# A graph layer with routed experts: the gate stage in 14 equal batches, slot blocks of 492 columns and two sets of expert weights

## The diff under test

The slot block is a quarter of the capacity, rounded up: 4 tiles of 123 slots, 492 columns, in place of 512; zeroing, slot loads and turns go by 123 partitions. The gate goes in 14 batches of 7 tiles, with six row buffers of 7 tiles in place of three of 14, and x buffers of 7 tiles; its weights, its bias and the first x are loaded at the end of the edge stage. The experts have raw buffers of their own for w1 and w2, and two sets of split weights; the loads and splits for the next expert are made in blocks 1 to 3 of the present one.

```diff
-        self.block = 512
-        self.blocks = ceil_div(self.capacity, self.block)
+        self.blocks = ceil_div(self.capacity, 4 * P)
+        self.slot_tile = ceil_div(self.capacity, 4 * self.blocks)
+        self.block = 4 * self.slot_tile
...
 # edges
-                    sp.dma_start(D["buf"][ds(c * 2 * P - 6 * P, 2 * P), :].rearrange("(p k) n -> p k n", k=2), zeros[:])\
+                    sp.dma_start(D["buf"][ds(c * 2 * ZP - 6 * ZP, 2 * ZP), :].rearrange("(p k) n -> p k n", k=2), zeros[0:ZP])\
...
+            sp.dma_start(T["gate_x_first"][:], x[0:first, :].rearrange("(t p) n -> p t n", p=P)).then_inc(gate_loaded, 16)
+            sp.dma_start(T["gate_w"][:], gate_w.rearrange("(k p) e -> p k e", p=P)).then_inc(gate_loaded, 16)
+            sp.dma_start(T["gate_b"][:], gate_b.rearrange("(a b e) -> a b e", a=1, b=1).to_broadcast([P, 2 * z.turn, z.experts]))\
+              .then_inc(gate_loaded, 16)
             sp.wait_ge(zeroed, 16 * ZC)
+            sp.wait_ge(gate_loaded, 48)
...
 # route
-    TR, XR, RR = 3, 4, 3
-    sizes = [U] + [2 * U] * ((NT - 2 * U) // (2 * U)) + [U]
+    TR, XR, RR = 3, 4, 6
+    sizes = [U] * (NT // U)
...
-        xb = [sb(f"gate_x{i}", [P, 2 * U, z.dim]) for i in range(2)]
-        rows = [sb(f"slot_row{i}", [P, 2 * U, R]) for i in range(RR)]
+        xb = [sb(f"gate_x{i}", [P, U, z.dim]) for i in range(2)]
+        rows = [sb(f"slot_row{i}", [P, U, R]) for i in range(RR)]
...
-                for u in range(max(k, more)):
-                    if u < k:
-                        copy(firsts[b] + u)
+                for u in range(k):
                     if u < more:
                         relu(b + 1, u)
-                    if u == k // 2 and b > 0:
+                    copy(firsts[b] + u)
+                    if u == 2 and b > 0:
                         exps(b - 1)
...
-                    if b > 0 and u == k // 3:
+                    if b > 0 and u == 2:
                         choose(b - 1)
-                    if b > 0 and u == k - 2:
+                    if b > 0 and u == 5:
                         give_slots(b - 1)
...
-                    if b > 0 and u == sizes[b] // 2 + 1:
+                    if b > 0 and u == 3:
                         count(b - 1)
...
 # experts
-        w_raw = sb("w_raw", [P, K1 * z.hidden])
-        w1_high, w1_low = sb("w1_high", [P, K1, z.hidden]), sb("w1_low", [P, K1, z.hidden])
+        w1s, w2s = sb("w1_raw", [P, K1, z.hidden]), sb("w2_raw", [P, K2, z.dim])
+        w1_highs, w1_lows = ([sb(f"w1_{n}{i}", [P, K1, z.hidden]) for i in range(2)] for n in ("high", "low"))
...
-        xs = [sb(f"slot_rows{b}", [P, TB, R]) for b in range(NB)]
+        xs = [sb(f"slot_rows{b}", [PR, TB, R]) for b in range(NB)]
...
-                if b == 1:
-                    load_w2(m, i)
+                if b == 1 and not (last_pair(m) and i == 1):
+                    load_w1(*next_expert(m, i))
+                if b == 2 and not (last_pair(m) and i == 1):
+                    load_w2(*next_expert(m, i))
...
+            load_w1(0, 0, True)
+            load_w2(0, 0, True)
...
-                    if b == 0 and f == 1:
-                        split_w2(m, i, first and i == 0)
+                    if b == 0 and f == 1 and first and i == 0:
+                        split_w2(0, 0, True)
+                    if b == 2 and f == 1 and not (last_pair(m) and i == 1):
+                        split_w1(*next_expert(m, i))
+                    if b == 3 and f == 1 and not (last_pair(m) and i == 1):
+                        split_w2(*next_expert(m, i))
...
-                    if b == NB - 1:
-                        split_w1(*following(m, i, b)[0:2], False)
```

More of the change, by code:

```diff
@@ L536, in in_threes, with edges @@
         group(numbered(max(a, b), end))
-def edges(nc, z, edge_attr, T, D, acc):
+def edges(nc, z, edge_attr, x, gate_w, gate_b, T, D, acc):
     C, G, W, DC = z.chunks, CHUNK_STEPS, z.row, z.dot_chunks
@@ L593, in edges @@
         zeros_set, zeroed, acc_zeroed = sem("zeros_set"), sem("zeroed"), sem("acc_zeroed")
+        gate_loaded = sem("gate_loaded")
         zeros = sb("zeros", [P, 2, z.slot_row])
-        ZC = z.experts * z.slots // (2 * P)
-        assert z.experts * z.slots == ZC * 2 * P and 3 + ZC < DC - 1
+        ZP = z.slot_tile
+        ZC = z.experts * z.slots // (2 * ZP)
+        assert z.experts * z.slots == ZC * 2 * ZP and 3 + ZC < DC - 1
         ZW = z.dim
@@ L686, in _ @@
             in_threes(sp, DC, C, without_edges)
+            first = z.turn * P
+            sp.dma_start(T["gate_x_first"][:], x[0:first, :].rearrange("(t p) n -> p t n", p=P)).then_inc(gate_loaded, 16)
+            sp.dma_start(T["gate_w"][:], gate_w.rearrange("(k p) e -> p k e", p=P)).then_inc(gate_loaded, 16)
+            sp.dma_start(T["gate_b"][:], gate_b.rearrange("(a b e) -> a b e", a=1, b=1).to_broadcast([P, 2 * z.turn, z.experts]))\
+              .then_inc(gate_loaded, 16)
             sp.wait_ge(zeroed, 16 * ZC)
+            sp.wait_ge(gate_loaded, 48)
         @block.vector
@@ L1046, in route @@
         sem = z.semaphore
[L1047 to L1048 removed]
+        xb = [sb(f"gate_x{i}", [P, U, z.dim]) for i in range(2)]
+        x_of = lambda b: T["gate_x_first"] if b == 0 else xb[b % 2]
+        rows = [sb(f"slot_row{i}", [P, U, R]) for i in range(RR)]
         slot = [sb(f"slot_of{i}", [P, 2 * U], I32) for i in range(RR)]
@@ L1052, in route @@
         std = sb("gate_std", [P, 2 * U])
-        gw, gb = sb("gate_weights", [P, K, E]), sb("gate_bias", [P, 2 * U, E])
+        gw, gb = T["gate_w"], T["gate_b"]
         gwc = sb("gate_centred", [P, K, E])
@@ L1067, in route @@
         psC, psG = ps("route_ps"), ps("gate_mean_ps")
-        w_loaded, w_summed, w_centred, inv_ready = map(sem, ("gate_w_loaded", "gate_w_summed", "gate_w_centred", "inv_ready"))
+        w_summed, w_centred, inv_ready = map(sem, ("gate_w_summed", "gate_w_centred", "inv_ready"))
         x_loaded = [sem(f"gate_x_loaded{i}") for i in range(2)]
+        x_loads = lambda b: 16 * (len(range(2 - b % 2, b + 1, 2)) + (b == last))
         sent = [sem(f"rows_sent{i}") for i in range(RR)]
@@ L1087, in load @@
                 full = sizes[b] - (b == last)
-                if b >= 2:
+                if b >= 3:
                     sp.wait_ge(x1_ready, end(b - 2))
@@ L1104, in store @@
                       .then_inc(stored[b % RR], 16)
-            load(0)
-            sp.dma_start(gw[:], gate_w.rearrange("(k p) e -> p k e", p=P)).then_inc(w_loaded, 16)
-            sp.dma_start(gb[:], gate_b.rearrange("(a b e) -> a b e", a=1, b=1).to_broadcast([P, 2 * U, E])).then_inc(w_loaded, 16)
             load(1)
+            load(2)
             for b in range(NB):
                 store(b)
-                if b + 2 < NB:
+                if 2 < b + 2 < NB:
                     load(b + 2)
@@ L1153, in _ @@
                 more = sizes[b + 1] if b < last else 0
-                for u in range(max(k, more)):
-                    if u < k:
-                        copy(firsts[b] + u)
+                for u in range(k):
                     if u < more:
                         relu(b + 1, u)
-                    if u == k // 2 and b > 0:
+                    copy(firsts[b] + u)
+                    if u == 2 and b > 0:
                         exps(b - 1)
                 deviations(b)
+                for u in range(k, more):
+                    relu(b + 1, u)
             exps(last)
@@ L1173, in add @@
             def add(b, u):
-                if u == 0:
-                    v.wait_ge(x_loaded[b % 2], 16 * uses(b, 2) + 16 * (b == last))
+                if u == 0 and b > 0:
+                    v.wait_ge(x_loaded[b % 2], x_loads(b))
                 v.wait_ge(relu_ready, firsts[b] + u + 1)
                 row = rows[b % RR][:, u, 0:z.dim]
-                nc.vector.tensor_tensor(row, row, xb[b % 2][:, u, :], ALU.add).then_inc(x1_ready, 1)
+                nc.vector.tensor_tensor(row, row, x_of(b)[:, u, :], ALU.add).then_inc(x1_ready, 1)
             def statistics(b, u):
@@ L1334, in experts @@
 def experts(nc, z, w1, b1, w2, b2, T, D, out):
-    E, NB, K1, K2, TB = z.experts, z.blocks, z.k1, z.k2, z.block // P
+    E, NB, K1, K2, TB, PR = z.experts, z.blocks, z.k1, z.k2, 4, z.slot_tile
     HR, RAW, M, R = 4, 3, 2, z.slot_row
@@ L1349, in experts @@
         assert K1 * z.hidden == K2 * z.dim and NB == 4 and z.dim == M * P
-        w_raw = sb("w_raw", [P, K1 * z.hidden])
-        w1s, w2s = (w_raw[:].rearrange("p (k n) -> p k n", k=k) for k in (K1, K2))
-        w1_high, w1_low = sb("w1_high", [P, K1, z.hidden]), sb("w1_low", [P, K1, z.hidden])
-        w2_high, w2_low = sb("w2_high", [P, K2, z.dim]), sb("w2_low", [P, K2, z.dim])
+        w1s, w2s = sb("w1_raw", [P, K1, z.hidden]), sb("w2_raw", [P, K2, z.dim])
+        w1_highs, w1_lows = ([sb(f"w1_{n}{i}", [P, K1, z.hidden]) for i in range(2)] for n in ("high", "low"))
```

(102 more changed lines are left out.)

1 line of the change is left out of this document (removed).

## The computation

```python
x = x + gnn(layernorm(x), edges)     # attention over the edges, segment sums, relu
h = layernorm(x)
probs = softmax(h @ gate_w + gate_b);  idx = argmax(probs)
pos = cumsum(one_hot(idx)) of its own expert - 1;  kept = pos < C      # C = ceil(1.25 * 12500 / 8) = 1954
buf[idx, pos] = h                                          # E x C x 256
y = relu(buf @ w1 + b1) @ w2 + b2                          # per expert
x = x + nan_to_num(y[idx, pos] * prob * kept)
```

## Where the time went without the edit

| | us |
|---|---|
| median of 3 runs (lowest to highest) | 3395.47 (3394.56 to 3400.73) |
| profiled execution, its own time | 3392.97 |
| its span in the trace | 3391.2 |
| TensorE busy over the span | 2555.5 |
| VectorE busy | 2092.4 |
| ScalarE busy | 1904.2 |
| GpSimd busy | 1865.6 |
| 2350.3 to 2550.7, first to last scatter of the gate: TensorE, VectorE, ScalarE, GpSimd busy | 106.73, 87.73, 77.47, 99.63 of 200.4 |
| 2576.4 to 3391.2, the expert stage from its first product: TensorE, VectorE, ScalarE busy | 779.25, 491.56, 439.14 of 814.8 |

### One profiled run, no edit

One profiled execution on the slowest core, in us unless ns is written; L12 is line 12 of the kernel. 1 busy time (PEld: TensorE's weight loads), 2 busy tenths in 40 slices (PEclk: granted clock), 3 DMA queues, 4 the chain that ended last, 5 costly groups with the idle time before them and its releaser, 6 DMA issues. The chain is left out here.

```text
span 3391.2 us, 56543 instructions
## 1 busy us (share of the span) xinstructions
PE 2555.5 (75%) x9027; PEld 1715.9 (51%) x9027; DVE 2092.4 (62%) x9574; ACT 1904.2 (56%) x4921; POOL 1865.6 (55%) x1944
## 2 busy tenths in 40 slices
PE   6836777777777777777776777765556999999998
PEld 5723343434434444344433343435555777877776
DVE  6556666666666666666666666654533665666664
ACT  3546565655656656565565656655433555555554
POOL 4067777777777777777777777760551112111121
PEclk9957777676777776776677767875557999999999
DMA  6666666665666666665555655433532212112110
GB/s 189 184 186 170 169 173 172 174 173 169 169 173 180 170 169 171 168 181 157 157 156 160 163 160 156 109 94 121 194 116 74 62 45 63 56 55 70 62 43 14
DMA packets 423706, 460.17 MB, mean 136 GB/s; under 512 B 71719, under 2 KB 353754, under 8 KB 423447
## 3 DMA queue, kind: packets, MB, share of 16 engines
q0 software_dynamic: 91344, 243.87, 26.1%
q1 hardware_dynamic: 305123, 187.58, 18.9%
q10 hardware_dynamic: 26980, 26.23, 2.5%
HBM read 389.00 MB, written 77.70 MB: 138 GB/s over the span
## 5 line engine op out<-in xcount | busy, mean ns | idle before, releaser
L613 POOL DMA_INDIRECT gathered<-node_rows,chunk_src x1664 | 1590.4, 956 | 607.2 <-issue 462.7
L1004 PE MATMUL sums<-gathered,onehot 128*128 128x257 f32 x3328 | 1422.8, 555 | 470.5 <-DVE node_sums L855 202.1
L1004 PEld LDWEIGHTS sums<-gathered,onehot 128*128 128x128 f32 x3328 | 762.6, 263 | 947.0 <-issue 401.6
L934 ACT ACTIVATE onehot<-dist,prob,neg_prob 128x128 f32<-128x128 f32 x1664 | 806.0, 484 | 505.8 <-PE sums L1004 499.1
L855 DVE TENSOR_TENSOR node_sums<-sums,node_sums 128x257 f32 x1560 | 648.5, 416 | 67.8 <-DVE node_sums L855 35.8
L923 ACT ACTIVATE dist<-iota,neg_pos 128x128 f32<-128x128 f32 x1664 | 643.6, 387 | 8.2 <-issue 8.1
L1667 POOL DMA_INDIRECT out<-slot_out,slot_rows x128 | 140.6, 1098 | 697.0 <-DVE slot_out L1627 665.3
L703 DVE CUSTOM_DVE_ANT_0 edge_rows<-edge_rows,we_attn 128x128 f32<-128x128 f32 x1568 | 433.3, 282 | 6.2 <-DMA edge_rows<-in_edge_attr 6.1
L1573 DVE TENSOR_TENSOR h_low<-h_raw,h_high 128x512 fp32r<-128x512 f32 x256 | 175.6, 690 | 299.4 <-ACT h_high L1540 299.4
L852 DVE SCALAR_TENSOR_TENSOR node_sums<-node_sums,factor,sums 128x257 f32 x104 | 50.2, 482 | 416.9 <-PE sums L1004 228.1
L1537 ACT ACTIVATE h_raw<-exp_psH,b1s 128x512 f32<-128x512 f32 x256 | 178.5, 697 | 148.0 <-PE exp_psH L1472 135.3
(11 more groups left out here) (218 smaller groups left out, 3054.1 us busy)
## 6 DMA issues: line engine op xcount, KB each, us to landing
edge_rows<-in_edge_attr SPq DMA_DIRECT2D x195, 512.0 KB
gathered<-node_rows,chunk_src POOLq DMA_INDIRECT x1664
expert_rows<-zeros SPq DMA_DIRECT2D x64, 260.0 KB
slot_rows<-expert_rows SPq DMA_DIRECT2D x32, 520.0 KB, 3.7
w_raw<-in_L_ffn_w SPq DMA_DIRECT2D x16, 1024.0 KB, 5.9
node_rows<-node_row ACTq DMA_DIRECT2D x13, 903.0 KB, 7.2
node_x<-in_x ACTq DMA_DIRECT2D x13, 896.0 KB, 6.5
gate_x<-in_x SPq DMA_DIRECT2D x6, 1792.0 KB, 15.4
```

The lines of the kernel that those rows point to most:

```text
L613: pool.indirect_dma_start(rows[i][:, g, 0:W], None, D["table"][:, :], bass.IndirectOffsetOnAxis(idx[i][:, g:g + 1], 0)).then_inc(gathered[ ...
L934: nc.scalar.activation(onehot[:, g % RING, :], dist[:, g % RING, :], ACT.Relu, scale=neg_prob[i][:, g:g + 1], bias=prob[i][:, g:g + 1]).th ...
L1004: nc.tensor.matmul(sums[g % RING][:, 0:S], onehot[:, g % RING, :], rows[i][:, g, 0:S], start=True, stop=True).then_inc(step_summed, 1)
```

## Expected

TensorE was taken to pace the experts; the gate lost time to TensorE's bias wait and ScalarE's scatter wait. 28 + 27 + 20 + 50 - 3 = 122 us gave 3273 us, range 3240 to 3320.

## Measured

Change in run time: -3.9%.

The changed kernel takes 3263.98 us (median of 4 runs, 3262.45 to 3265.13), the kernel before beside it 3396.98 us: 0.9607 of its time, 95% interval 0.9591 to 0.9624, or 133 us less. 122 us were forecast (3273 us).

What follows compares the result with a forecast made beforehand.

Steps and rivals of the forecast that it cites:

- narrower blocks: Expert stage: TensorE's two products go by columns, so 492 instead of 512 save 0.87 us a block, 28 us over 32 blocks.
- weights ready ahead: Expert boundaries: twin weights end TensorE's 3.9 us wait for w1's split and w2's arrival; seven boundaries give 27 us.
- the preload: Gate start: TensorE waited 23.78 us for the gate bias; loaded during the edges it costs nothing, counted as 20 us.
- the gate's rounds: Gate: six buffers of seven tiles remove ScalarE's scatter wait; 14 tiles take 23.5 us, not 31.87; 50 us over six rounds.
- the first expert: Start of the expert stage: w2 now goes ahead of the slot rows, for which 3 us are taken off the gain.
- a rival, in the zeroing writes of the edge stage: Badly spread 123-partition transfers: each of 64 zeroing writes delays edge rows 3 us or more, 192 us, 3465 us; slower 0.03.

## Review

### Why the forecast held, and where its terms were off

The forecast was 28 us from narrower blocks, 27 from weights ready ahead, 20 from the preload and 50 from the gate's rounds, less 3 at the first expert. The time fell by 133 us, not 122. The main cause of the gain is the gate stage, 88 of the 130.6 us of the span, and in it the row buffers: with three buffers of 7 tiles in place of six the changed kernel took 3349.51 us, 85.5 us more. The sum came nearer than its terms, and that is luck in part: the gate gave 17.6 us beyond its rounds' 50, and the preload, the first expert and the last scatters took some 10 us back.

1. *The rounds of the gate, 50 us.* The mechanism was right: ScalarE's relu had waited for the scatters that free its buffer. The size was the step that was off. A round of 14 tiles was put at 23.5 us, with the queues' 204 GB/s as one bound; it takes 20.46. The queues went on to 270 GB/s at 87% busy and were no bound at 204. TensorE is what now seems to set the round, busy 37.93 of 40 us. From first to last scatter the gate lost 59.2 us.

2. *The start of the gate, which had no term beside the preload.* The first scatter came 28.8 us sooner after the start of the stage (20.5 us, not 49.3). With the loads put back into the gate it came at 40.9 us, so 20.4 us are the preload and 8.4 us something else: VectorE gives out the slots of a batch at the sixth tile of the next batch of 7, where it did so at the thirteenth of a batch of 14. That reading of the code was not tried alone.

3. *Short batches are not what frees the gate.* The forecast named six buffers of seven tiles, and these hold as many rows as three of fourteen did. What counts in these runs is how many batches lie between a scatter and the next use of its buffer: with a fourth buffer of 14 tiles alone the kernel before took 3338.24 us, 57.7 us less. Its first rounds, 18.14 us, are shorter than the 20.46 of two short batches, but then GpSimd's scatters, 19.1 to 19.7 us for 14 tiles, hold it, and from first to last scatter it takes 141.4 us, where the change has 140.2. The short batches let the change have those buffers in the storage of before, and with the earlier first scatter its gate takes 191.8 us even without the preload, against 202.1 with the fourth buffer of 14.

4. *The preload, 20 us, "it costs nothing".* The gate's first addition did come 21.9 us sooner after the stage's start (1.8 us, not 23.7), but the bias load takes 22.1 us to land in the edge stage as well, and gathered rows wait until it has: one wait of 22.26 us, where the longest at that place had been 4.6. In ten of these us the gathers moved 11 packets, against 386 without the preload, while GpSimd issued as many. The edge stage's products took 2091.3, 2095.0, 2092.2 and 2091.7 us from first to last in the four kernels with the preload, and 2087.1, 2086.8 and 2088.9 us in the three without it. With the loads put back the changed kernel was 16.6 us slower, so that is what the preload is worth here. Of the 6.1 us by which the gate starts later, 1.9 us were there before the first product of the edges.

5. *Narrower blocks, 28 us.* A block fell by 1.00 us, not 0.87: the two products gave 0.97, more than in proportion to their columns, and the transposes of the slot rows 0.03. That is 31 us. With 512 columns put back the kernel was only 22.2 us slower. Slot rows in 123 partitions landed 5.5 us later at the first expert (14.72 against 9.22 us), and the last output scatters, at 1.40 us each in place of 0.97, add 2.4 us to the end. A load of slot rows with the queues to itself kept 0.19 of the 16 DMA engines busy with 123 partitions, which is 3 of them, and moved 63 GB/s, against 0.87 and 239 GB/s with 128. The Trainium skill, in "DMA: Bandwidth & Descriptors" under "Why a DMA increments its semaphore by 16 and not by 1", says that a transfer issued by a hardware queue is spread over the largest number of engines up to 16 that divides the slowest dimension of both its sides; for 123 that comes to 3, an estimate by this rule. The trace agrees, with its 0.19 of 16. The forecast had considered such transfers only as a rival, in the zeroing writes of the edge stage, where they would hold up the edges by 192 us. That did not come about: without the preload the edge stage took 2088.9 us with 123 partitions and 2086.8 and 2087.1 with 128.

6. *Weights ready ahead, 27 us.* From the start of the first product with w2 (exp_psY) to that of the last block's, the kernel before took 772.0 us, the change with 512 columns put back 745.5 and the change 714.4. So the seven boundaries gave 26.5 us and the columns 31.1. The size came out by luck: it was read from one boundary, which cost 3.9 us, while the seven cost 2.6 to 5.7 us. The forecast put the whole cost to waiting for loads and splits. TensorE was indeed idle for 17.7 us in all before the first products of an expert, but 6.6 us more lay in the first 18 of these products, which ran slower than inside an expert; after three of the seven pauses the granted clock was 0.57 to 0.73. VectorE's splits inside the blocks cost TensorE nothing: from 2600 to 3200 us it was busy 600.00 us, where it had been 583.73. With one set put back into the narrower kernel the price was 35.7 us, more than the 27: the first 18 matmuls ran at a lower clock after all seven pauses (12.4 us more than inside an expert, against the 6.6), and the pauses came to 22.6 us in place of 17.7. An argued reason for the longer pauses: VectorE's work at the end of a block (tests of y of 1024 columns, the split of w1) does not shrink with the block while TensorE's does.

7. *The first expert, 3 us.* The stretch from the first load to the first product went from 15.8 to 22.3 us, so 6.5 were lost. The forecast put that to w2 going ahead of the slot rows and left the 123 partitions out. With 128 partitions the change took 16.9 us there, and with one set of weights, where w2 goes behind the first slot rows, 19.0 us. So w2 ahead costs 1.0 us with 128 partitions, 123 partitions cost 3.2 us with w2 behind, and the two together cost more than their sum.

### What to carry to other kernels

When an engine waits for a buffer that a slow consumer frees, count the batches between the write and the next use: one more buffer, or batches half as long with twice as many buffers in the same storage, takes the consumer off the round, and a shorter batch with as few buffers does not. Short batches also bring the first result sooner, so compare whole stages and not one round. A load moved ahead under other work is free only if the transfers of that work don't wait for it: look at the longest wait there, before and after. A tile cut to the exact need saves what the columns take, but a partition count like 123 has a price in transfers, which shows wherever one of them is waited for.

### What the runs showed of the hardware that was not expected

- A broadcast load of 56 KB to 128 partitions in short runs (the bias) took 21.3 us to land in the kernel before and 22.1 us in the change, while 896 KB of x took 5.1 us before. While its packets of 32 bytes went out, the indirect gathers beside it moved 11 packets in 10 us, where they moved 386 without it.
- GpSimd was busy for 1.404 us with an indirect scatter of 123 rows to the output and for 0.972 us with one of 128 rows; landing took 4.5 and 2.4 us (medians).
- A load of slot rows alone in the queues kept 0.19 of the 16 DMA engines busy with 123 partitions and 0.87 with 128.
- In the gate the granted clock stayed at 0.50, the level of 1.2 GHz, although the records have TensorE busy 37.93 of 40 us there, with weight loads for 35.94 us and 8-column products.
- With one set of weights TensorE was idle for 3.0 to 3.6 us at each expert's boundary, and the next 18 products took 5.60 to 6.90 us in place of 4.16, at a granted clock of 0.58 to 0.74. In the kernel before, where it was idle for 2.3 to 2.7 us, the clock was lower after three of the seven boundaries.
